# A third normalisation and a row projection by groups inside the dense stage, and geometric weights made beside the reload of the records

## What was changed

`build_chosen` also does the third normalisation, the projection and the writes to `h_d`. VectorE's `gated` works a whole group: the gated sum, the statistics and five short operations; `scales` adds four more after ScalarE's square root. ScalarE then normalises the group's five tiles, and carries each unit out of PSUM twice, after the transposes and after the products. TensorE's new work (`turn_back`, `spin`) is queued behind its last layer 2. SP writes each group of `m.h` and each unit of `spun` to DRAM as they come. Three slots each hold `rt` and `spun`. The reorderings of the features are gone: the 256x256 weight matrix is stored with its rows and columns interleaved, made by eight matmuls with one-hot matrices.

`build_reload` now makes the geometric weights. SP issues 13 loads of weights ahead of its two loads of records; TensorE and VectorE run the chain of products; the results go to a DRAM buffer `wts_d` by four DMAs, which are awaited before the stage ends, and come back at the start of `build_chosen` by two loads. The separate stages `layer_norm`, the two `move`, `scale_logits`, `build_geometric_weights` and `project` are gone from this place. Unused functions are deleted.

```diff
-def build_reload(nc, m):
-
+def build_reload(nc, m, a):
...
+            for i, n in enumerate(names):
+                sp.dma_start(w[:, i, :], a["L1_gnn_" + n]).then_inc(s_in, 16)
+            sp.dma_start(w_s[:, :], a["L1_gnn_lin_scalar_w"]).then_inc(s_in, 16)
...
                 sp.dma_start(m.rec[:, cut[i]:cut[i + 1], :], view[:, cut[i]:cut[i + 1], :]).then_inc(s_rec[i], 16)
+            sp.wait_ge(s_ev, 5)
+            sp.dma_start(m.wts_d[0:64, 0:256], low[:, :]).then_inc(s_out, 16)
+            sp.dma_start(m.wts_d[64:128, 0:256], high[:, :]).then_inc(s_out, 16)
+            sp.dma_start(m.wts_d[0:64, 768:832], w_s[:, :]).then_inc(s_out, 16)
+            sp.wait_ge(s_ev, 6)
+            sp.dma_start(m.wts_d[:, 256:768], kron[:, :]).then_inc(s_out, 16)
+            sp.wait_ge(s_out, 64)
...
+            pe.wait_ge(s_in, 16 * 13)
+            for k, i in enumerate((LS0, LS1, T00, T11, T01, T10)):
+                last = pe.transpose(ps[0][:, k, :], w[:, i, :], i64)
+            last.then_inc(s_tr, 1)
...
+            pe.wait_ge(s_ev, 5)
+            for half in range(2):
+                to, rows = ps_k[:, half * D:(half + 1) * D], half * 128
+                for k in range(3):
+                    at = PADS - k
+                    pe.matmul(to, pick[:, at + rows:at + rows + 128], fill[:, at:at + D], start=k == 0, stop=False)
+                last = pe.matmul(to, pick_x[:, rows:rows + 128], fill_x[:, :], start=False, stop=True)
+            last.then_inc(s_tr, 1)
...
+            dve.tensor_scalar(fill[:, PADS:PADS + 190:3], ps[1][:, 5, :], ctp, None, ALU.mult).then_inc(s_ev, 1)
+            dve.wait_ge(s_tr, 5)
+            dve.tensor_copy(kron[:, :], ps_k[:, :]).then_inc(s_ev, 1)
             for i in range(4):
                 dve.wait_ge(s_rec[i], 16)
             dve.tensor_copy(m.src[:, :], m.rec[:, :, R_SRC]).then_inc(s_src, 1)
...
+            sp.dma_start(m.w_all[:, 0:768], m.wts_d[:, 0:768]).then_inc(s_wts, 16)
+            sp.dma_start(m.w_all[0:64, 768:832], m.wts_d[0:64, 768:832]).then_inc(s_wts, 16)
+            plain, turned_rows = rows(m.h_d[:, 0:D]), rows(m.h_d[:, D:2 * D])
+            for g in range(NG):
+                sp.wait_ge(s_n3, g + 1)
+                for p in PARTS:
+                    gs = slice(g * G, (g + 1) * G)
+                    sp.dma_start(plain[p, gs, :], m.h[p, gs, :]).then_inc(s_plain, 16)
+                for i in range(UNITS):
+                    q = UNITS * g + i
+                    sp.wait_ge(s_spun, q + 1)
+                    for p in PARTS:
+                        sp.dma_start(turned_rows[p, span(g, i), :], spun[q % RT][p, 0:len(tiles(g, i)), :]
+                                     ).then_inc(s_kept[q % RT], 16)
+            sp.wait_ge(s_plain, 16 * len(PARTS) * NG)
+            for r in range(RT):
+                sp.wait_ge(s_kept[r], 16 * len(PARTS) * len(range(r, UNITS * NG, RT)))
+            sp.wait_ge(s_wts, 32)
...
+            def turn_back(g, i):
+                q = UNITS * g + i
+                pe.wait_ge(s_n3, g + 1)
+                if q >= 2:
+                    pe.wait_ge(s_ht3, q - 1)
+                for n, j in enumerate(tiles(g, i)):
+                    for k in range(2):
+                        at = (q % 2) * 512 + (2 * n + k) * 128
+                        last = pe.transpose(ps_h[0][:, at:at + P], m.h[:, j, k * 128:(k + 1) * 128], m.ident[0:P, 0:P])
+                last.then_inc(s_tr3, 1)
+
+            def spin(g, i):
+                q = UNITS * g + i
+                pe.wait_ge(s_ht3, q + 1)
+                if q >= 2:
+                    pe.wait_ge(s_spun, q - 1)
+                for n in range(len(tiles(g, i))):
+                    at = (q % 2) * 512 + n * D
+                    for k in range(2):
+                        last = pe.matmul(ps_h[1][0:P, at:at + D], rt[q % RT][:, n, k, :], w_d[:, k, :],
+                                         start=k == 0, stop=k == 1)
+                last.then_inc(s_mm3, 1)
+
+            pe.wait_ge(s_g, NG * NF)
+            pe.wait_ge(s_wts, 32)
+            units = [(g, i) for g in range(NG) for i in range(UNITS)]
+            turn_back(*units[0])
+            for q, unit in enumerate(units):
+                if q + 1 < len(units):
+                    turn_back(*units[q + 1])
+                spin(*unit)
...
+            def root_back(g):
+                act.wait_ge(s_a3, A_STEPS * g + A_STEPS)
+                act.activation(rs[:, g * G:(g + 1) * G], rs[:, g * G:(g + 1) * G], ACT.Sqrt).then_inc(s_sq3, 1)
+
+            def normalised(g):
+                act.wait_ge(s_b3, B_STEPS * g + B_STEPS)
+                for j in range(g * G, (g + 1) * G):
+                    last = act.activation(m.h[:, j, :], m.x[:, j, :], ACT.Identity, bias=nmr[:, j:j + 1],
+                                          scale=rs[:, j:j + 1])
+                last.then_inc(s_n3, 1)
+
+            def turned_back(g, i):
+                q, n = UNITS * g + i, len(tiles(g, i))
+                act.wait_ge(s_tr3, q + 1)
+                if q >= RT:
+                    act.wait_ge(s_mm3, q - RT + 1)
+                at = (q % 2) * 512
+                act.activation(rt[q % RT][:, 0:n, :, :],
+                               ps_h[0][:, at:at + n * 256].rearrange("p (n k c) -> p n k c", k=2, c=128)[:, :, :, 0:P],
+                               ACT.Copy).then_inc(s_ht3, 1)
+
+            def spun_out(g, i):
+                q, n = UNITS * g + i, len(tiles(g, i))
+                act.wait_ge(s_mm3, q + 1)
+                if q >= RT:
+                    act.wait_ge(s_kept[q % RT], 16 * len(PARTS) * (q // RT))
+                at = (q % 2) * 512
+                act.activation(spun[q % RT][:, 0:n, :], ps_h[1][0:P, at:at + n * D].rearrange("p (n d) -> p n d", d=D),
+                               ACT.Copy).then_inc(s_spun, 1)
+
+            for g in range(NG):
+                root_back(g)
+                normalised(g)
+                turned_back(g, 0)
+                if g:
+                    spun_out(g - 1, 2)
+                turned_back(g, 1)
+                spun_out(g, 0)
+                turned_back(g, 2)
+                spun_out(g, 1)
+            spun_out(NG - 1, 2)
...
-            def gated(j):
-                dve.wait_ge(s_e, UNITS * (j // G) + j % G // 2 + 1)
-                dve.scalar_tensor_tensor(m.x[:, j, :], m.h[:, j, :], w[:, j:j + 1], m.x[:, j, :], ALU.mult, ALU.add)
+            def gated(g):
+                js = slice(g * G, (g + 1) * G)
+                for j in range(g * G, (g + 1) * G):
+                    dve.wait_ge(s_e, UNITS * g + j % G // 2 + 1)
+                    dve.scalar_tensor_tensor(m.x[:, j, :], m.h[:, j, :], w[:, j:j + 1], m.x[:, j, :], ALU.mult, ALU.add
+                                             ).then_inc(s_x3, 1)
+                for j in range(g * G, (g + 1) * G):
+                    dve.wait_ge(s_x3, j + 1)
+                    dve.bn_stats(st[:, j, :], m.x[:, j, :]).then_inc(s_st3, 1)
+                dve.wait_ge(s_st3, (g + 1) * G)
+                ch = Chain(dve, s_a3)
+                ch.n = A_STEPS * g
+                ch(dve.tensor_tensor(mv[:, js], st[:, js, 1], st[:, js, 4], ALU.subtract))
+                ch(dve.tensor_tensor(mv[:, js], mv[:, js], mv[:, js], ALU.mult))
+                ch(dve.tensor_tensor(rs[:, js], st[:, js, 2], st[:, js, 5], ALU.add))
+                ch(dve.tensor_scalar(rs[:, js], rs[:, js], 1.0 / D, EPS, ALU.mult, ALU.add))
+                ch(dve.scalar_tensor_tensor(rs[:, js], mv[:, js], 0.25, rs[:, js], ALU.mult, ALU.add))
+                assert ch.n == A_STEPS * (g + 1)
+
+            def scales(g):
+                js = slice(g * G, (g + 1) * G)
+                ch = Chain(dve, s_b3)
+                ch.n = B_STEPS * g
+                ch(dve.tensor_tensor(mv[:, js], st[:, js, 1], st[:, js, 4], ALU.add))
+                ch(dve.tensor_scalar(mv[:, js], mv[:, js], -0.5, None, ALU.mult))
+                dve.wait_ge(s_sq3, g + 1)
+                ch(dve.reciprocal(rs[:, js], rs[:, js]))
+                ch(dve.tensor_tensor(nmr[:, js], mv[:, js], rs[:, js], ALU.mult))
...
-                    if g == NG - 1 and i == 0:
-                        gates()
-                        for j in range(G * (NG - 1)):
-                            gated(j)
+                    if g == NG - 1:
+                        if i == 0:
+                            gates()
+                        gated(i)
+                        if i:
+                            scales(i - 1)
                     biased(g, i)
             assert done == NT
-            for j in range(G * (NG - 1), NT):
-                gated(j)
+            for n in range(UNITS, NG):
+                gated(n)
+                scales(n - 1)
+            scales(NG - 1)
...
-        build_chosen(nc, m, a)
-
-        layer_norm(nc, m, "n3", m.x, m.h)
+        m.w_all = sb("w_all", [128, 832], to=edges)
```

(67 more changed lines are left out.)

360 lines of the change are left out of this document (58 added, 302 removed).

## The program it belongs to

```python
x = x + graph_attention(layernorm(x), src, dst, edge_type, ...)
x = x + gated_ffn(layernorm(x), ...)       # the 1561 rows of largest router weight get w * FFN(row)
x = x + geometric(layernorm(x), edge_attr, ...)
x = x + mixture_ffn(layernorm(x), ...)
```

## Baseline

| | |
|---|---|
| median of 3 runs | 3268.53 us (3261.68 to 3274.55) |
| the profiled execution, its own time | 3271.05 us |
| its span | 3269.3 us |
| PE busy | 2492.6 us (76%) |
| DVE busy | 2244.9 us (69%) |
| POOL busy | 1500.1 us (46%) |
| ACT busy | 1384.3 us (42%) |
| DMA | 418.87 MB, mean 128 GB/s |

### Profiler output for the unedited kernel

The page is one execution under the profiler, slowest core; times in us unless marked ns, Lnnn a source line. Parts: engine busy times, 40 slices in busy tenths (PEclk is TensorE's granted clock), DMA queues, the critical chain, the costliest instruction groups (busy, mean ns, idle before and its releaser), DMA issues. The chain is left out here.

```text
span 3269.3 us, 47021 instructions
## 1 busy us (share of the span) xinstructions
PE 2492.6 (76%) x13323; PEld 1865.9 (57%) x13323; DVE 2244.9 (69%) x5192; ACT 1384.3 (42%) x5105; POOL 1500.1 (46%) x1419
## 2 busy tenths in 40 slices
PE   6566666347787777734994389888998889999997
PEld 3545555234554444422773356666666567799997
DVE  8866666369999999866783289999999852122222
ACT  1000000005666666732220078888888722233332
POOL 0577777447565656140000055555555304334442
PEclk9966666558888999866996789999999969999998
DMA  4223333678787888431000366666666470322222
GB/s 114 75 68 91 92 92 95 57 172 252 244 249 235 253 240 251 116 90 28 1 1 4 103 181 193 191 194 188 190 191 192 127 237 15 90 38 37 37 40 64
DMA packets 287562, 418.87 MB, mean 128 GB/s; under 512 B 118478, under 2 KB 200178, under 8 KB 286991
## 3 DMA queue, kind: packets, MB, share of 16 engines
q0 software_dynamic: 91456, 234.61, 25.2%
q1 hardware_dynamic: 163334, 176.51, 19.6%
q10 hardware_dynamic: 32520, 4.76, 1.4%
HBM read 358.17 MB, written 60.62 MB: 128 GB/s over the span
## 5 line engine op out<-in xcount | busy, mean ns | idle before, releaser
L1662 POOL DMA_INDIRECT g_rows<-h_d,src x416 | 420.6, 1011 | 676.1 <-POOLq L74 386.1
L1314 POOL DMA_INDIRECT a_strip<-kv_d,src x416 | 404.9, 973 | 305.3 <-DVE x L1457 133.9
L326 POOL DMA_INDIRECT rec_d<-o_rec_in,o_place x392 | 399.7, 1020 | 213.5 <-issue 115.0
L1345 ACT ACTIVATE x<-a_strip,x 128x64 f32<-128x64 f32 x1664 | 408.4, 334 | 139.2 <-PE a_psv L1390 139.1
L1390 PE MATMUL a_psv<-x 128*125 128x260 f32 x832 | 288.6, 451 | 127.1 <-DVE agg L1488 116.4
L1760 PE MATMUL g_psa<-g_msg,g_hot 128*125 128x256 f32 x832 | 237.6, 410 | 67.5 <-issue 63.6
L1390 PEld LDWEIGHTS a_psv<-x 128*125 128x125 f32 x832 | 142.9, 205 | 207.3 <-DVE agg L1488 178.2
L1760 PEld LDWEIGHTS g_psa<-g_msg,g_hot 128*125 128x125 f32 x832 | 143.3, 192 | 187.2 <-issue 167.8
L410 PE MATMUL o_ps_base<-o_run,o_lo_hot_t 125*128 125x26 f32 x782 | 160.9, 357 | 116.6 <-DVE o_run L540 115.3
L2623 DVE TENSOR_TENSOR e_w1s<-e_psy,e_room 128x256 f32<-128x256 f32 x56 | 23.8, 425 | 288.1 <-PE e_psy L2826 288.1
L410 PEld LDWEIGHTS o_ps_base<-o_run,o_lo_hot_t 125*128 125x128 f32 x782 | 149.2, 285 | 126.2 <-DVE o_run L540 124.9
(11 more groups left out here) (436 smaller groups left out, 5441.9 us busy)
## 6 DMA issues: line engine op xcount, KB each, us to landing
a_row<-rows_d SPq DMA_DIRECT2D x104, 256.0 KB
hot_d<-x SPq DMA_DIRECT2D x104, 250.0 KB, 2.9
g_hot<-hot_d SPq DMA_DIRECT2D x104, 250.0 KB
o_row<-dst_rows_d SPq DMA_DIRECT2D x98, 256.0 KB, 4.0
o_row_lo<-lo_rows_d SPq DMA_DIRECT2D x98, 128.0 KB, 4.4
e_w<-in_L_ffn_W1p SPq DMA_DIRECT2D x8, 1024.0 KB
e_w<-in_L_ffn_W2p SPq DMA_DIRECT2D x8, 1024.0 KB
a_strip<-kv_d,src POOLq DMA_INDIRECT x416
```

The lines of the kernel that those rows point to most:

```text
L326: pool.indirect_dma_start(out=m.rec_d[:, :], out_offset=bass.IndirectOffsetOnAxis(ap=place[s % RP][:, u:u + 1], axis=0), in_=rec_in[:, U * ...
L1314: pool.indirect_dma_start(out=strip[:, lane.start + u, place:place + 2, :].rearrange("p a d -> p (a d)"), out_offset=None, in_=m.kv_d[:, : ...
L1345: act.activation(msg[b][:, u, h, 0:HD], strip[:, lane.start + u, place, h * HD:(h + 1) * HD], ACT.Copy, scale=w[:, k * U + u, h:h + 1])
L1662: pool.indirect_dma_start(out=rows[r][:, u, 64:576], out_offset=None, in_=m.h_d[:, :], in_offset=bass.IndirectOffsetOnAxis(ap=m.src[:, s * ...
```

## On the chip

New time over old: 0.9773, so faster.

The changed kernel takes 3196.88 us (median of 8 runs, 3184.84 to 3201.53) against 3271.34 us for the kernel before (8 runs). The ratio is 0.9773, with a 95% interval of 0.9754 to 0.9791: 74 us less (68 to 80 by the interval). The prediction was 3194, 74.5 less than the median it started from. The profiled execution has a span of 3193.0 us.

The account below looks back on a forecast made before the run. It took 132.5 us without overlap between dense and edge stage as what the change works on; -77 there and +2.5 in the reload stage gave -74.5, from the median 3268.53 to 3194 us, range 3182 to 3212.

Parts of the forecast that it names:

- The place of the gain: From the dense stage's last operation (1740.7) to the edge stage's first gather (1873.15): 132.5 us without overlap, which the change works on.
- the two terms of the sum: First gather 77 us earlier by the new chain, reload stage 2.5 us later: -74.5 us together.
- The chain's start: End of the dense stage: `scales(0)` ends at 1734.6, and TensorE starts the chain warm at 1738.3.
- Group 0's normalisation: ScalarE's 2.56 us, done by 1737.2 while TensorE is in layer 2 until 1738.2, so free.
- The period: Root to root in the chain: sum of one group's steps, burst 7.6 plus 4.2 outside, 11.8 us.
- rivals 1 and 2: TensorE's clock in the chain: 1, stays at 1.2 GHz, 3207, chance 0.14; 2, holds at full, 3185, chance 0.10.
- The reload stage: Ends 2.5 us later: records land about 1 later, writes of weights add 1.5; bounds 0 and 10.
- rival 3: Reload stage: SP's records have a rate of their own and come late, +7.5 us, 3202, chance 0.08.
- The chain of weights: Reload stage: about 18 us from some 643, done by 661, ahead of the records.
- The writes: SP's writes in the chain: hidden, about 5 us of each 11.8, as long as four pairs take less than a period.
- rivals 4 and 5: SP's writes: 4, they set the pace, 3240, chance 0.05; 5, they eat the whole gain, 3307, chance 0.02.
- the 260 GB/s: Rate read from a pair of 560 + 65 KB issued in 2.41 us, used for SP's writes in the chain.

## Looking back

### Why the prediction was right

- **The place of the gain** was read rightly: 132.5 us with one engine at a time. The agreement of the medians to a tenth of a us (74.5 and 74.5) is luck, as their interval is 12 us wide. By the traces the two terms of the sum were -78.7 and +3.5, where -77 and +2.5 were forecast: both were put too small, and in the sum the two errors cancel to within 0.7. The first gather was predicted at 1796.2 + 2.5 = 1798.7 and came at 1796.43.
- **The chain's start.** `scales(0)` was put at 1734.6 and ends at 1736.1, 1.5 late with layer 2 itself 2.0 late, so 0.5 early against layer 2: the nine short operations take 0.20 us each, not 0.25. Group 0's normalisation was free, as forecast.
- **The period** was put at 11.8 = 7.6 for the burst and 4.2 outside; measured are 11.4 = 7.5 and 3.9. Over four periods that is 1.6 of the 1.7 us by which the chain was shorter than forecast. That ScalarE's order makes the period a sum was shown by changing that order: 6.8. That the burst carries a price for the clock was shown by filling the gap: 9.5. The forecast took the clock of `project`'s bursts, and that held: rivals 1 and 2 (half clock, full clock) did not come.
- **The reload stage** is the term that was mis-sized: 2.5 forecast, 3.5 measured. 1.7 of it are the records' later landing (1 forecast, for the bytes of the weights). The 832 packets of the weights are 0.5 us at the rate of 1.70 per ns, which the prediction rounded up to 1; where the other 1.2 come from isn't shown. The remaining 1.8 are the writes (1.5 forecast), by another mechanism than the landing that was reckoned with: the issue itself was held up. SyncE's records were issued 8.3 us late (640.74 against 632.43) and the cast came 1.7 late, not the 8.2 of rival 3, and one queue did the work of two. The chain of weights took 17.1 us and was done at 661.8, against 18 and 661.
- **The writes** were forecast to be hidden, and rivals 4 and 5 stood on their not being so. Half as many bytes again left the chain at 45.6 us. One reading under this forecast doesn't hold, though: the 260 GB/s came from the time in which SyncE issued a pair, and that isn't the time of the transfer. The changed kernel issues a pair of 560 and 65 KB in 0.87 us, which would be 736 GB/s:

```profile
1753.21 0.87 SPq L1884 DMA_DIRECT2D h_d<-h  x2
```

In the kernel whose groups come every 6.8 us, the writes pass 188 GB/s in pieces of 560 KB and less and are still no bound. The Trainium skill's page "DMA: Bandwidth & Descriptors", section "Measured (HBM→SBUF, 128 partitions, SWDGE, issued from GpSimd)", asks for batches of 1 MiB or more, which spoke against cutting four DMAs into forty; the traces don't agree that it costs anything in the chain, and the measurement decides.

One queue took 35.5 us for all records where two took 35.4. The Trainium skill's page "DMA: Bandwidth & Descriptors", section "Queues, rings and completion order", has each DMA engine take turns between the queues that have work; the trace agrees, as two queues with records passed 2551 and 2550 packets in the same 3 us.

What stays open: why one period in four is longer. In the changed kernel it is the second, in the kernel with the doubled writes the fourth. What can be seen is that the clock stays low for longer: in the changed kernel 3.4 us of the first burst and 6.2 of the second pass at a clock of about one half.

```profile
1749.16:1752.54 3.38, 3.38 (x12) 0.51 0.00 0
1760.25:1766.41 6.16, 6.16 (x19) 0.52 0.25 73
```

### What to carry to other kernels

Look for stretches in which one engine works at a time, and reckon a new chain by its order of instructions: an engine that serves group after group makes the period a sum, and putting the next group's first steps between this one's last ones bought 18 us here, some 7 of them because TensorE's clock no longer fell. Work that is moved into an idle wait costs nothing only if its loads stand ahead in the queue and its results don't leave behind long transfers: the first was worth 20 us, the second 1.6 us of the stage, of which the runs don't show that they reach the end. And the start of something late in a trace moves by some us between executions, so a small effect is read from the length of the stage in which it lies.

### What the runs showed of the hardware

- Four loads of 32-byte records take 35.5 us from one queue and 35.4 from two, at 1.70 packets per ns in all.
- Issuing a DMA into a queue that still holds such records held the issuer: 10.18 us for a 64 KB write behind SyncE's records, 16.43 us for two loads of 16 KB, 5.51 us for the write in ScalarE's queue. The same write with no records ahead was issued in 0.47 us.
- TensorE at a granted clock of 0.50 takes 1.10 us for four transposes and 0.65 at 1.00. A gap of 3.9 us between bursts let it fall each time; a gap of 1.2 us didn't.
